# A four-layer diffusion-transformer kernel: normalisation on ScalarE, new orders of work, table loads ahead of waits, residual in its bank, first biases in one load

## The edit

Five things: `norm` goes from VectorE (x minus mean, times rstd) to ScalarE (x times rstd, plus a bias), and GpSimd makes that bias, minus mean times rstd, in two more instructions of `rstd`. ScalarE runs a one-element activation of the next function (`need`) ahead of the semaphore waits of a step whose function has another table. The gated residual multiplies in its PSUM bank instead of into a buffer `res`. The biases of the first four modulation chunks come in one load. All orders are new, and the transfers of the SyncE queue are one explicit list.

```diff
-        neghalf = sb("neghalf", [P, 2])
+        neghalf = sb("neghalf", [P, 4])
+        nmr = sb("nmr", [P, 4, 2])
...
-        res = sb("res", [P, 2, C])
+        spare = sb("spare", [P, 1])
...
-                if n + 2 < len(CHUNKS):
+                if EARLY <= n + 1 < len(CHUNKS) - 1:
                     load_mbias(n + 2)
...
             load_ada(0)
-            load_mbias(0)
+            sp.dma_start(early_bias[:, :], dram["L0_xcond_b_ada"][0:512 * (EARLY - 1)].partition_broadcast(B)).then_inc(s_early, 16)
             load_x(0)
-            load_mbias(1)
             load_ada(1)
+            load_mbias(EARLY - 1)
...
-                    pool.wait_ge(s_vare, varied[0])
-                    nc.gpsimd.tensor_tensor(rstd[:, a, :], vare[:, a, :], neghalf[:, :], ALU.pow).then_inc(s["rstd"], 1)
+                    pool.wait_ge(s_vare, 3 * varied[0] - 2)
+                    nc.gpsimd.tensor_tensor(rstd[:, a, :], vare[:, a, :], neghalf[:, 0:2], ALU.pow).then_inc(s_vare, 1)
+                    pool.wait_ge(s_vare, 3 * varied[0] - 1)
+                    nc.gpsimd.tensor_tensor(nmr[:, a, :], mv[:, a, :, 0], rstd[:, a, :], ALU.mult).then_inc(s_vare, 1)
+                    pool.wait_ge(s_vare, 3 * varied[0])
+                    nc.gpsimd.tensor_tensor(nmr[:, a, :], nmr[:, a, :], neghalf[:, 2:4], ALU.mult).then_inc(s["rstd"], 1)
...
+            table = [ACT.Silu, 0]
+
+            def need(func):
+
+                if table[0] != func:
+                    table[0] = func
+                    if table[1]:
+                        act.wait_ge(s_table, table[1])
+                    table[1] += 1
+                    nc.scalar.activation(spare[:, :], one[:, :], func).then_inc(s_table, 1)
+
             def act_step(kind, g, a, i):
...
+                if kind == "xe" or (kind == "e" and not (cfg["topk"] and a == X)):
+                    need(ACT.Exp)
+                elif kind == "ua":
+                    need(cfg["act"])
...
+                elif kind == "norm":
+                    wait(act, "rstd", g, a)
...
+                    x = cin[:, g % 2, :, :] if a == CX else xr[:, 2 * j:2 * j + 2, :]
+                    for q in range(2):
+                        ins = nc.scalar.activation(xn[:, a, q, :], x[:, q, :], ACT.Identity, bias=nmr[:, a, q:q + 1],
+                                                   scale=rstd[:, a, q:q + 1])
+                    ins.then_inc(s["norm"], 1)
...
                 if cfg["gate"][a] is not None:
-                    if res_read[q]:
-                        wait(dve, *res_read[q])
-                    res_read[q] = (bank_kind, g, a, q)
-                    link(nc.vector.tensor_tensor(res[:, q, :], src, gate[:, a, g % 2, q, :], ALU.mult))
-                    src = res[:, q, :]
+                    link(nc.vector.tensor_tensor(src, src, gate[:, a, g % 2, q, :], ALU.mult))
                 nc.vector.tensor_tensor(x, src, x, ALU.add).then_inc(s[bank_kind], 1)
...
-                elif kind == "norm":
-                    wait(dve, "rstd", g, a)
...
-                    for q in range(2):
-                        ins = nc.vector.tensor_scalar(xn[:, a, q, :], x[:, q, :], mv[:, a, q, 0:1], rstd[:, a, q:q + 1],
-                                                      ALU.subtract, ALU.mult)
-                    ins.then_inc(s["norm"], 1)
...
-                    dve.wait_ge(s_mbias[n % 2], 16 * (n // 2 + 1))
+                    if n < EARLY - 1:
+                        dve.wait_ge(s_early, 16)
+                        bias = early_bias[:, 512 * n:512 * n + w]
+                    else:
+                        dve.wait_ge(s_mbias[n % 2], 16 * ((n - EARLY + 1) // 2 + 1))
+                        bias = mbias[:, n % 2, 0:w]
```

The first stretch of VectorE's order, before and after (every engine's is rewritten in this manner):

```diff
-        """mo.M5+1 c.S2+1 c.S3+1 c.X0+0 rest.X0+0 c.X1+0 rest.X1+0 c.X2+0 rest.X2+0 c.X3+0 mo.M6+1 rest.X3+0
-        norm.S0+3 mo.M0+4 c.S4+1 c.S5+1 ve.X0+0 c.S6+1 c.S7+1 stat.S0+4 mo.M1+4 c.X4+0 on.S0+1 rest.X4+0 c.X5+0
...
+        """c.S0+1 c.S1+1 ve.S0+1 ve.X0+0 c.S2+1 c.S3+1 c.X0+0 rest.X0+0 c.X1+0 rest.X1+0 c.X2+0 mo.M5+1 rest.X2+0
+        mo.M0+6 c.X3+0 mo.M6+1 rest.X3+0 c.S4+1 c.S5+1 c.S6+1 mo.M1+7 c.S7+1 on.S0+1 stat.S0+4 c.X4+0 rest.X4+0
...
```

More of the change, by code:

```diff
@@ L66 @@
[L66 to L70, removed]
@@ L92 @@
-        out_proj.S1+0 V.X1-1 S.S0+1 out_turn.X1-1 v.X0+0""",
+        """out_proj.S1+0 mtn.M1+2 S.S0+1 mch.M2+3 v.S0+1 v.X0+0 x_turn.X0+0 ctx_turn.X0+1 mtn.M2+2 t.S0+1 q.X0+0
+        mch.M3+2 S.X0+0 t.S1+1 mch.M5+1 t.S2+1 mtn.M5+0 mtn.M6+0 x_turn.S0+2 t.S3+1 mch.M6+1 mch.M0+4 mtn.M0+6
+        t.X1+0 t.X0+0 mch.M4+2 mtn.M3+2 V.S0+1 S.S1+1 t.X2+0 k.S0+2 q.S0+2 t.X3+0 t.S4+1 out_turn.S0+1 S.X1+0
+        V.X0+0 t.S5+1 t.S6+1 t.S7+1 out_back.S0+1 out_turn.X0+0 V.S1+1 k.X0+1 out_back.X0+0 out_turn.S1+1
@@ new lines @@
+        mtn.M4+2 t.X4+0 out_proj.S0+1 out_proj.X0+0 out_back.S1+1 mch.M1+6""",
+        """k.X0+0 out_proj.S1+0 v.S0+1 t.X5-1 t.X6-1 t.X7-1 S.S0+1 V.X1-1 x_turn.X0+0 out_turn.X1-1 mtn.M5+0
+        grp.M4+0 grp.M0+1 t.S0+1 out_back.X1-1 q.X0+0 out_proj.X1-1 t.S2+1 t.S1+1 S.X0+0 t.S3+1 down.M1-2
+        x_turn.M0-1 grp.M1+1 x_turn.S0+2 V.S0+1 up.M0-1 mch.M5+1 up.M1-1 t.X0+0 up.M2-1 v.X0+0 out_turn.S0+1
+        up.M3-1 up.M4-1 t.X1+0 S.S1+1 mtn.M6+0 q.S0+2 out_back.S0+1 t.X2+0 up.M5-1 t.X3+0 grp.M2+1 up.M6-1
@@ new lines @@
+        S.X1+0 t.S4+1 V.X0+0 t.S5+1 t.S6+1 t.S7+1 grp.M3+1 out_proj.S0+1 V.S1+1 out_turn.X0+0 up.M7-1
+        out_back.X0+0 out_turn.S1+1 k.S0+2 ctx_turn.X0+1 mch.M6+1 t.X4+0 out_back.S1+1 down.M0-1 out_proj.X0+0""",
+        """t.X5-1 t.X6-1 out_proj.S1+0 t.X7-1 v.S0+1 ctx_turn.X0+0 V.X1-1 S.S0+1 out_turn.X1-1 x_turn.X0+0 k.X0+0
+        out_back.X1-1 q.X0+0 t.S1+1 t.S0+1 out_proj.X1-1 S.X0+0 t.S3+1 t.S2+1 x_turn.S0+2 down.M1-2 x_turn.M0-1
+        t.X0+0 V.S0+1 S.S1+1 t.X1+0 t.X2+0 out_turn.S0+1 up.M0-1 t.X3+0 up.M1-1 out_back.S0+1 up.M2-1 v.X0+0
@@ new lines @@
+        up.M3-1 up.M4-1 V.X0+0 S.X1+0 t.S4+1 up.M5-1 t.S5+1 t.S6+1 q.S0+2 out_proj.S0+1 t.S7+1 out_turn.X0+0
+        t.X4+0 V.S1+1 up.M6-1 out_back.X0+0 up.M7-1 k.S0+2 out_turn.S1+1 out_proj.X0+0 down.M0-1 out_back.S1+1""",
+        """t.X5-1 t.X6-1 out_proj.S1+0 t.X7-1 v.S0+1 V.X1-1 S.S0+1 out_turn.X1-1 x_turn.X0+0 k.X0+0 out_back.X1-1
+        q.X0+0 t.S1+1 t.S0+1 out_proj.X1-1 S.X0+0 t.S3+1 t.S2+1 x_turn.S0+2 down.M1-2 x_turn.M0-1 t.X0+0 V.S0+1
+        S.S1+1 t.X1+0 t.X2+0 out_turn.S0+1 up.M0-1 t.X3+0 up.M1-1 out_back.S0+1 up.M2-1 v.X0+0 up.M3-1 V.X0+0
@@ new lines @@
+        S.X1+0 t.S4+1 t.S5+1 t.S6+1 q.S0+2 out_proj.S0+1 t.S7+1 out_turn.X0+0 t.X4+0 V.S1+1 out_back.X0+0 k.S0+2
+        out_turn.S1+1 out_proj.X0+0 down.M0-1 out_back.S1+1""",
+        """k.X0+0 out_proj.X0-1 out_back.S1+0 t.X5-1 t.X6-1 out_proj.S1+0 t.X7-1 S.S0+1 V.X1-1 up.M3-2 v.S0+1
+        out_turn.X1-1 x_turn.X0+0 down.M0-2 t.S0+1 out_back.X1-1 q.X0+0 out_proj.X1-1 t.S1+1 down.M1-2
+        x_turn.S0+2 S.X0+0 t.S2+1 x_turn.M0-1 t.S3+1 q.S0+2 up.M0-1 t.X0+0 V.S0+1 S.S1+1 t.X1+0 v.X0+0 t.X2+0
@@ new lines @@
+        out_turn.S0+1 t.X3+0 k.S0+2 out_back.S0+1 V.X0+0 t.S4+1 t.S5+1 out_proj.S0+1 t.S6+1 out_turn.X0+0 t.S7+1
+        up.M1-1 S.X1+0 V.S1+1 out_back.X0+0 up.M2-1 out_turn.S1+1 t.X4+0""",
+        """t.S4+0 V.X0-1 t.S5+0 t.S6+0 out_back.S0+0 t.S7+0 S.X1-1 V.S1+0 up.M0-2 out_turn.X0-1 up.M1-2
+        out_back.X0-1 out_proj.S0+0 out_turn.S1+0 t.X4-1 out_proj.X0-1 t.X5-1 S.S0+4 out_back.S1+0 t.X6-1 t.X7-1
+        out_proj.S1+0 v.S0+4 up.M2-2 t.S0+1 V.X1-1 t.S1+1 t.S2+1 k.X0+0 out_turn.X1-1 t.S3+1 x_turn.X0+0 up.M3-2
@@ L115 @@
-        ke.S0+1 ot.S0+0 ua.M2-2 e.S4+0 o.X0-1 e.S5+0 e.S6+0""",
+        """norm.X0+0 h.X0+0 e.S0+1 qe.X0+0 e.S1+1 me.M2+3 ch.X0+1 xe.X0+0 me.M5+0 xe.X1+0 e.S2+1 xe.X2+0 e.S3+1
+        me.M6+0 h.S0+2 xe.X3+0 e.X0+0 o.S0+1 e.X1+0 e.X2+0 ke.S0+2 qe.S0+2 norm.S0+3 e.X3+0 me.M0+8 e.S4+1
+        e.S5+1 e.S6+1 me.M1+8 o.X0+0 e.S7+1 xe.X4+0 me.M3+2 ot.S0+1 xe.X5+0 o.S1+1 e.X4+0 ke.X0+1 me.M4+2
+        xe.X6+0 ot.X0+0 xe.X7+0 ot.S1+1""",
+        """ke.X0+0 e.X5-1 e.X6-1 e.X7-1 norm.X0+0 o.X1-1 h.X0+0 me.M5+0 go.M4+0 go.M0+1 ot.X1-1 e.S0+1 qe.X0+0
@@ new lines @@
+        e.S1+1 e.S2+1 e.S3+1 norm.M0-1 xe.X0+0 h.M0-1 h.S0+2 go.M1+1 xe.X1+0 o.S0+1 ua.M0-1 ua.M1-1 ua.M2-1
+        e.X0+0 xe.X2+0 norm.C0+1 xe.X3+0 ua.M3-1 ua.M4-1 e.X1+0 me.M6+0 qe.S0+2 ot.S0+1 e.X2+0 go.M2+1 ua.M5-1
+        ua.M6-1 e.X3+0 e.S4+1 o.X0+0 e.S5+1 e.S6+1 e.S7+1 go.M3+1 xe.X4+0 xe.X5+0 o.S1+1 ua.M7-1 ot.X0+0 ke.S0+2
+        ch.X0+1 xe.X6+0 norm.S0+3 e.X4+0 ot.S1+1 xe.X7+0""",
+        """e.X5-1 e.X6-1 e.X7-1 norm.S0+2 ch.X0+0 o.X1-1 norm.X0+0 h.X0+0 ke.X0+0 ot.X1-1 qe.X0+0 e.S0+1 e.S1+1
@@ new lines @@
+        e.S2+1 h.S0+2 norm.M0-1 e.S3+1 h.M0-1 e.X0+0 o.S0+1 e.X1+0 e.X2+0 ua.M0-1 e.X3+0 ua.M1-1 ot.S0+1
+        norm.C0+1 ua.M2-1 ua.M3-1 ua.M4-1 o.X0+0 e.S4+1 ua.M5-1 e.S5+1 e.S6+1 qe.S0+2 e.S7+1 o.S1+1 e.X4+0
+        ua.M6-1 ua.M7-1 ot.X0+0 ke.S0+2 ot.S1+1""",
+        """e.X5-1 e.X6-1 e.X7-1 norm.S0+2 o.X1-1 norm.X0+0 h.X0+0 ke.X0+0 ot.X1-1 qe.X0+0 e.S0+1 e.S1+1 e.S2+1
```

(82 more changed lines are left out.)

94 lines of the change are left out of this document (9 added, 85 removed), and 8 rows, old and new, of the table ORDER.

## The computation

```python
def _ln(x):
    m = x.mean(-1, keepdims=True); v = jnp.mean((x - m) ** 2, -1, keepdims=True)
    return (x - m) * jax.lax.rsqrt(v + EPS)
# layer 0 (of 4)
m = silu(mod) @ w_ada + b_ada              # 9 rows of 256: shifts, scales, gates
h = _ln(x) * (1 + sc_msa) + sh_msa
x = x + _self_attn(h, ...) * g_msa
h = _ln(x) * (1 + sc_mca) + sh_mca
x = x + _topk_cross_attn(h, context, ...) * g_mca      # top 16 of 128 scores
h = _ln(x) * (1 + sc_mlp) + sh_mlp
x = x + _swiglu(h, ...) * g_mlp
# layers 1 and 2: plain cross-attention with no gate on it, gelu MLP; layer 1 also normalises the context
# layer 3: rotary q and k, no gates, exact gelu
```

## The kernel as it stood

| | before |
|---|---|
| median of 3 runs | 1797.11 us (1796.82 to 1798.46) |
| profiled execution, its own time | 1797.09 us |
| its span | 1795.3 us |
| PE busy | 1685.4 us (94%) |
| DVE busy | 1389.2 us (77%) |
| ACT busy | 1088.2 us (61%) |
| POOL busy | 487.2 us (27%) |
| mean granted TensorE clock | 0.991 |
| chain that ended last | PE 73%, DVE 16%, issue 5%, ACT 3%, SPq 1% |
| ACT, one activation 128x256 with a bias (L833) | 477 ns |
| ACT table loads | 149 of 1283 ns: 60 at L878, 49 at L912, 25 at L905, 14 at L864, 1 at L745 |

### Its profile

The page is one execution under the profiler, slowest core; times in us unless marked ns, Lnnn a source line. Parts: engine busy times, 40 slices in busy tenths (PEclk is TensorE's granted clock), DMA queues, the critical chain, the costliest instruction groups (busy, mean ns, idle before and its releaser), DMA issues.

```text
span 1795.3 us, 39335 instructions
## 1 busy us (share of the span) xinstructions
PE 1685.4 (94%) x13963; PEld 1378.8 (77%) x13963; DVE 1389.2 (77%) x4018; ACT 1088.2 (61%) x2280; POOL 487.2 (27%) x515
## 2 busy tenths in 40 slices
PE   4868999999989999999999999999999999999997
PEld 2556777777777788888888888888888888888876
DVE  1799999999999867677776676666677888888862
ACT  1445666777767655665665655566566665666663
POOL 1244554454455221112122222111222221121110
PEclk8989999999999999999999999999999999999999
DMA  7400101221210020000001110000101110000000
GB/s 250 126 12 28 57 19 60 78 66 48 62 28 25 28 65 19 13 19 20 18 28 45 51 42 19 8 19 19 31 19 31 39 30 13 13 13 13 3 11 13
DMA packets 54872, 67.39 MB, mean 38 GB/s; under 512 B 3692, under 2 KB 45929, under 8 KB 54425
## 3 DMA queue, kind: packets, MB, share of 16 engines
q1 hardware_dynamic: 54528, 64.85, 11.6%
q10 hardware_dynamic: 152, 0.04, 0.0%
HBM read 56.27 MB, written 8.60 MB: 36 GB/s over the span
## 4 chain that ended last, share of the span: by engine, by line
PE 73%; DVE 16%; issue 5%; ACT 3%; SPq 1%; DMA 0%; POOL 0%; ACTq 0%; DVEq 0%; POOLq 0%
PE bank L1277 12%; PE bank L1206 12%; PE bank L1288 10%; PE bank L1237 10%; PE bank L1247 7%; PE bank L1226 6%; PE bank L1267 6%; PE bank L1203 5%; PE bank L1254 3%; DVE arena L956 2%; DVE arena L969 2%; PE bank L1136 2%; DVE top L966 2%; DVE top L952 2%; DVE xr L988 2%
## 5 line engine op out<-in xcount | busy, mean ns | idle before, releaser
L1056 DVE TENSOR_REDUCE mx<-bank 128x4 f32<-128x512 f32 x448 | 304.6, 680 | 110.2 <-PE bank L1226 109.3
L878 ACT ACTIVATE arena<-bank 128x512 f32<-128x512 f32 x448 | 249.1, 603 | 192.0 <-PE bank L1237 189.6
L1237 PE MATMUL bank<-const,arena 128*128 128x128 f32 x2048 | 293.4, 277 | 38.8 <-ACT arena L878 16.3
L1060 DVE TENSOR_TENSOR arena<-bank,mx 128x512 f32<-128x512 f32 x448 | 309.8, 692 | 15.5
L1237 PEld LDWEIGHTS bank<-const,arena 128*128 128x128 f32 x2048 | 233.6, 141 | 99.4 <-issue 42.6
L1277 PE MATMUL bank<-arena,wm 128*128 128x256 f32 x1280 | 301.1, 384 | 4.6 <-DVE arena L1094 3.1
L1277 PEld LDWEIGHTS bank<-arena,wm 128*128 128x128 f32 x1280 | 235.1, 191 | 42.2 <-issue 6.5
L1206 PE MATMUL bank<-arena,wa 128*128 128x256 f32 x1024 | 246.2, 384 | 1.9 <-ACT arena L787 1.9
L1288 PE MATMUL bank<-wm,arena 128*128 128x256 f32 x1024 | 233.7, 381 | 4.0 <-ACT arena L878 3.0
L687 POOL TENSOR_TENSOR vare<-mv,const 128x2 f32<-128x2 f32 x104 | 20.3, 195 | 782.8 <-DVE mv L1015 782.8
L1288 PEld LDWEIGHTS bank<-wm,arena 128*128 128x128 f32 x1024 | 190.9, 190 | 33.1 <-ACT arena L878 3.9
(11 more groups left out here) (88 smaller groups left out, 2460.6 us busy)
## 6 DMA issues: line engine op xcount, KB each, us to landing
arena<-mods_dram SPq DMA_DIRECT2D x56, 256.0 KB, 3.5
arena<-in_ctx_dram SPq DMA_DIRECT2D x16, 256.0 KB, 3.7
arena<-cT_dram SPq DMA_DIRECT2D x16, 256.0 KB, 2.7
wm<-in_L_xcond_w_ada_dram SPq DMA_DIRECT2D x4, 512.0 KB, 6.3
xr<-in_x_dram SPq DMA_DIRECT2D x8, 256.0 KB, 7.4
wm<-in_L_xcond_w_m_dram SPq DMA_DIRECT2D x1, 2048.0 KB, 7.4
cT_dram<-arena SPq DMA_DIRECT2D x8, 256.0 KB, 3.3
wa_dram<-arena SPq DMA_DIRECT2D x8, 256.0 KB, 3.8
```

The lines of the kernel that those rows point to most:

```text
L878: nc.scalar.activation(p, src[:, :], ACT.Exp, scale=SCALE).then_inc(s["e"], 1)
L1056: link(nc.vector.tensor_reduce(mx[:, r, :], sc, AX.X, ALU.max))
L1060: nc.vector.tensor_tensor(prob[:, r, :, :], sc, mx[:, r, :].unsqueeze(2).to_broadcast([P, HG, T]), ALU.subtract).then_inc(s["c"], 1)
L1237: ins = turn(dst[:, h * T:(h + 1) * T], prob[:, r, h, :], ident)
```

## Expected

The prediction took TensorE to bound the kernel, busy 1685.4 us of a span of 1795.3. Its terms, 8 + 9 + 4 = 21 us off 1797, gave 1776 us, with a range of 1759 to 1791.

## On the chip

New time over old: 0.9738, so faster.

The changed kernel took 1749.95 us (median of 4 runs, 1748.48 to 1752.72), the kernel before 1797.16 us in the same comparison: a ratio of 0.9738, with a 95% interval of 0.9721 to 0.9755, or 47 us less. That is outside the range of the prediction, on the fast side. The profiled execution took 1751.21 us, its span is 1749.0 us.

The account below looks back on a forecast made before the run.

Parts of the forecast that it names:

- The middle layers: Middle layers: only 3.8 us of 150 are idle on TensorE, so little is to be had there.
- a term of 4 us: TensorE's waits for normalisation, 7.0 us in nine waits, and for an exponential behind a table load: 4 us saved.
- The residual, called neutral: Gated residual multiplied in its PSUM bank: claimed to be neutral, with no saving counted.
- VectorE in layer 0: Layer 0: VectorE gives up normalisations worth 19.5 us; half counted, 9 us, as TensorE is nearly as full.
- The start: Kernel start: the 8.16 us wait for the layer-0 bias transfer goes with one early load of four biases; 8 us saved.
- The other side: ScalarE's queue stops at late normalisations, 0.5 us for each of 104, giving 1828 us; chance of slower by over 0.2%: 0.06.

## Afterwards

### Why the prediction was wrong

The change took the kernel from 1797.16 to 1749.95 us, 47 us; 1776 us was forecast, 21 us, with 1759 as the lower bound. The direction was right, the size was not.

**The middle layers, the step that failed.** The prediction read 3.8 us of idle TensorE in 150 us of layers 1 and 2 and concluded that little was to be had there; it had only a term of 4 us for TensorE's waits for a normalisation or an exponential, in the whole kernel. They gave 23 us, half of the gain. A steady item of layer 1 held two waits of TensorE: 0.8 us for a residual and 0.5 us for an exponential. With the residual multiplied in its PSUM bank alone, in the kernel before, the first wait went and the item fell from 50.4 to 49.4 us; with the table loads ahead of the waits alone, the second went and it fell to 49.6 us. So a gap of 0.8 us cost 1.0, and one of 0.5 cost 0.8, because the matmuls after a wait lose their overlap with those before (1.99 us for eight that take 1.73 us back to back) and that counts as busy. The table loads ahead of the waits were worth 18 us on the kernel before (1779.03 us); the transposes' waits for the normalisation stayed (7.0 us before, 6.5 after). The Trainium skill, page "Perfetto Trace Analysis", section "Identifying the Most-Contended Engine", says that the share of matmul busy time is no good measure of how near TensorE is to its limit; by that, 97.5% busy was no ceiling, and the trace agrees: TensorE's busy time over the whole kernel fell from 1685.4 to 1674.0 us for the same 13963 matmuls.

**The residual, called neutral.** The prediction put the residual in its bank at nothing, without a reason. It was not neutral. On the kernel before it was worth 14 us (1783.14 us), and its buffer put back into the changed kernel cost 13.6 us (1763.53 us). The traces show why: the addition with both operands in SBUF took 1.54 us when it started with GpSimd's addition of 1.27 us, and 0.42 us in most other places; with one operand in PSUM all 192 took at most 0.43 us. The trace of before had it, as a mean of 599 ns for this instruction where the form that reads PSUM takes 420, and the prediction did not look there. The Trainium skill, page "SBUF — State Buffer", section "Who interferes with whom", states that a VectorE instruction with two SBUF inputs contends with a GpSimd instruction that reads SBUF, and calls the pair of ports that they share an exclusive lock. The 1.54 us beside the 1.27 us agree with it roughly: a full wait and the instruction's own 0.42 us would make 1.69.

**VectorE in layer 0, under-sized.** The prediction took the normalisation's median of 406 ns, 19.5 us over layer 0, and counted half, 9 us. Layer 0 gained 13.9 us in all. With the normalisation alone back on VectorE in the changed kernel, its steps set by hand, layer 0 took 18.6 us more. The mechanism was right and the term too small twice over. VectorE is busy 95% of layer 0, and 3.8 us less of its work went with 3.4 us less time for two items, not with half of it; that makes some 14 us over the layer, and the rest may be the place of the steps. And the normalisations that run in layer 0 took 34.1 us, not 19.5: there are 54 instructions and not 48, and the median hid 13 of more than 0.6 us, the longest of 1436 ns, the maximum that stood in the row; they come to 11 us above the rest's 0.42 us each. All 13 ran beside a GpSimd instruction, most of them beside one of 1.27 us that started with them, so this is the residual's collision a second time. The move costs 6.2 us in layers 1 and 2, where ScalarE has the longer way (a steady item of 48.7 against 48.3 us), so it is worth 9 to 13 us net.

**The start, right in size and wrong in path.** The wait of 8.16 us for a bias transfer was to go, for 8 us. It went, and a wait of 7.0 us for the store of a modulation row took its place and ended 0.5 us earlier than the bias had landed. The first scores came 9.1 us earlier all the same, because the last eight matmuls of the early modulation chunks (4.97 us, at a granted clock of 0.55) and the first normalisation with its transposes now run ahead of that wait and not behind it. The first item gave back 4.2. So the size of this term was luck. The load and the orders made it together; no run separates them.

**The other side.** The risk named was that ScalarE would stop in its queue at a normalisation whose inputs are late, for 1828 us. It is real, and it is the orders that avert it: with the normalisation moved to ScalarE alone, in the kernel before and with its steps set by hand, the kernel took 1870.01 us, 69 more than the one before beside it, and ScalarE waited 99.2 us for GpSimd's bias, against 32.2 us in the changed kernel.

**The main cause, outright.** The change removes waits of TensorE and work of a nearly full VectorE. In layers 1 and 2 (23 us of the 47) TensorE waited, once each in a steady item, for a residual held by GpSimd and for a late table load. The first two parts remove these waits one each on the old orders (12.0 and 10.5 us in the two layers), and the new orders, as they stand, remove them too: with either part taken out of the changed kernel, a steady item stays at 48.7 and 48.3 us, though the held instruction of 1.54 us is back, since its bank is now needed 2.97 us after the MLP's product and no longer 1.3 us. That holds while the normalisation is on ScalarE: with it on VectorE, in a bad place, the two parts taken out as well cost 7.3 us in these layers, and TensorE waited for the residual 14 times. In layer 0 each of the three parts, taken out alone, costs time on the new orders: 10.5 us (residual), 5.8 us (tables) and 18.6 us (normalisation); that these are more than the 13.9 us gained there suggests that without them the new orders would be the slower ones in layer 0. The start gave 9.1 us. On the old orders the residual and the tables gained 14 and 18 us alone, and together 32 us where the normalisation already stood on ScalarE (1870.01 to 1837.70 us), so there they add. Open is what the new orders are worth with all three parts undone in good places, which was not run.

### What to carry to other kernels

Measure a pipelined kernel by the period of one item, stage by stage, and not by the idle share of its busiest engine: every wait costs its gap and the overlap of the matmuls around it. Before costing an instruction by its median, look at the maximum and at how forms of one line differ; a second value about one GpSimd instruction longer points to a collision, and for the residual an operand in PSUM ended it. A step moved to another in-order engine is worth what its place in the queue makes of it: the same move ran from a gain of some 10 us to a loss of 69.

### What the runs showed of the hardware

- A VectorE addition over 128x256 with both operands in SBUF took 1.54 us when it started with GpSimd's addition of 1.27 us over 128x512, against 0.42 us by itself; the multiplication into its own PSUM bank took at most 0.433 us, against 0.426 us into SBUF.
- A VectorE normalisation over 128x256 (one tensor operand, in SBUF) took 1.43 us when it started with a GpSimd instruction of 1.27 us, against a median of 0.406 us.
- Eight matmuls of 256 columns took 1.99 us after a wait and 1.73 us back to back. An item of layer 1 in which TensorE waited 1.8 us took 50.3 us at a granted clock of 1.00 and 51.9 us at 0.97.
- The normalisation over 128x256 took 594 ns on ScalarE, with scale and bias both from SBUF, against 406 ns on VectorE; an activation of that size from PSUM with a bias took 477 ns.
- A change of table cost little more than its load. ScalarE of the changed kernel in order of time:

```profile
792.33 0.84 ACT L964 ACTIVATE arena<-bank,biasT 128x256 f32<-128x256 f32 x2
793.19 1.28 ACT L794 ACT_TABLE_LOAD   x1
794.49 0.20 ACT L794 ACTIVATE spare<-one 128x1 f32<-128x1 f32 x1
```

From the end of one activation (793.17) to the start of the next (794.49) it is 1.32 us. The Trainium skill, page "ScalarE: Activation LUTs", section "What ACT_TABLE_LOAD costs", gives 1283 ns for the load, which these rows show, and 1380 ns of drain on top, which they don't; here the measurement decides.
